# One order of work changed on four engines: the x2 transposes, the o product and the gate product in an attention and expert kernel

## The edit

TensorE's order in the body changes in two stages. In the first, the x2 transposes are taken out between the hidden products 0, 1 and the z product. In the second, the order after hidden products 2 and 3 was gate product, o product; it is now x2 transposes, o product, gate product. ScalarE's copy of x2 moves from behind gelu 1 to between gelu 2 and gelu 3. On VectorE, the attention sum and the sum of the second norm go ahead of the logits, and the mean of the second norm ahead of the shift of the logits. The code ahead of the loop is not changed.

```diff
@@ ScalarE, body
                     hidden(c, 0)
                     hidden(c, 1)
+                if z.exists():
+                    z_copied(z)
+
+                if c.exists():
+                    hidden(c, 2)
                 if b.exists():
                     second_norm_copied(b)
-                if z.exists():
-                    z_copied(z)
-
-                if c.exists():
-                    hidden(c, 2)
+                if c.exists():
                     hidden(c, 3)
@@ VectorE, body
                         run(score_max, s)
                         run(score_shift, s)
+                        run(attention_added, z)
+                        run(second_sum, z)
                         run(gate_logits, b)
                         run(gate_max, b)
-                        run(gate_shift, b)
-                        run(attention_added, z)
-                        run(first_ranks, b)
-                        run(second_sum, z)
-                        run(first_rank, b)
                         if z.exists():
                             norm_mean(1, z)
+                        run(gate_shift, b)
+                        run(first_ranks, b)
+                        run(first_rank, b)
                         run(first_choice, b)
@@ TensorE, body
                     hidden_product(c, 0)
                     hidden_product(c, 1)
-                if b.exists():
-                    if s.exists():
-                        wait(pe, qk_ready, s.m + 1)
-                    else:
-                        wait(pe, route_step, ROUTE_STEPS * (b.m - 1) + 1)
-                    second_norm_transposed(b)
                 if z.exists():
...
                     hidden_product(c, 2)
                     hidden_product(c, 3)
                 if b.exists():
-                    gate_product(b)
+                    if s.exists():
+                        wait(pe, qk_ready, s.m + 1)
+                    else:
+                        wait(pe, route_step, ROUTE_STEPS * (b.m - 1) + 1)
+                    second_norm_transposed(b)
                 if z.exists():
                     if s.exists():
                         wait(pe, soft_shifted, s.m + 1)
                     o_product(z)
+                if b.exists():
+                    gate_product(b)
                 if c.exists():
                     pair_product(c, 0)
```

More of the change, by code:

```diff
@@ L462, in body @@
                     hidden(c, 1)
-                if b.exists():
-                    second_norm_copied(b)
                 if z.exists():
@@ L469, in body @@
                     hidden(c, 2)
+                if b.exists():
+                    second_norm_copied(b)
+                if c.exists():
                     hidden(c, 3)
```

## The program it belongs to

```python
# x: (16 images, 32 rows, 32 wide, 64 channels), float32
n1 = layernorm(x)                                   # over the 64 channels
q, k, v = n1 @ Wq + bq, n1 @ Wk + bk, n1 @ Wv + bv  # q, k: 8 wide, v: 64 wide
x = x + softmax(q @ k.T) @ v                        # within each row of 32
t = x.reshape(16, 1024, 64)
n2 = layernorm(t)
probs = softmax(n2 @ gate_w + gate_b)               # 8 experts
cw = probs where it is one of the two largest, else 0
out = t + sum over e of cw[:, e] * (gelu(n2 @ W1[e] + b1[e]) @ W2[e] + b2[e])
```

## Where the time went without the edit

| | |
|---|---|
| time, median of 3 runs | 399.32 us (397.67 to 399.44) |
| profiled execution: its own time | 399.73 us |
| its span in the trace | 397.9 us |
| TensorE matmul busy | 370.2 us, 93% |
| VectorE busy | 308.7 us, 78% |
| ScalarE busy | 258.2 us, 65% |
| GpSimd busy | 255.2 us, 64% |
| chain that ended last | TensorE 64%, VectorE 14%, issue 11% |
| ScalarE waited for hidden products | 95.5 us |
| VectorE waited for the gate product | 21.0 us |
| VectorE's gy weighting waited for pair products | 22.5 us |

### One profiled run, no edit

One profiled execution on the slowest core, in us unless ns is written; L12 is line 12 of the kernel. 1 busy time (PEld: TensorE's weight loads), 2 busy tenths in 40 slices (PEclk: granted clock), 3 DMA queues, 4 the chain that ended last, 5 costly groups with the idle time before them and its releaser, 6 DMA issues.

```text
span 397.9 us, 8958 instructions
## 1 busy us (share of the span) xinstructions
PE 370.2 (93%) x2928; PEld 175.7 (44%) x2928; DVE 308.7 (78%) x704; ACT 258.2 (65%) x320; POOL 255.2 (64%) x231
## 2 busy tenths in 40 slices
PE   5588959999999999999999999999999999999982
PEld 5366433434444453535445454435453444443331
DVE  2367849978998979797988989797979687868442
ACT  1444975666768767676767787676767575757430
POOL 5767556767667686777677675867775445463533
PEclk9989998999999999999999999999999999999996
DMA  5990063173609090735437190917364361946651
GB/s 112 174 218 11 3 138 77 47 170 105 138 21 222 4 228 11 167 72 138 103 79 161 37 203 3 208 31 168 75 139 103 86 157 33 209 110 133 156 113 26
DMA packets 43946, 43.69 MB, mean 110 GB/s; under 512 B 31632, under 2 KB 35728, under 8 KB 43920
## 3 DMA queue, kind: packets, MB, share of 16 engines
q1 hardware_dynamic: 42736, 43.06, 48.5%
q10 hardware_dynamic: 1184, 0.30, 0.3%
HBM read 38.62 MB, written 4.72 MB: 109 GB/s over the span
## 4 chain that ended last, share of the span: by engine, by line
PE 64%; DVE 14%; issue 11%; DMA 3%; POOL 3%; ACT 1%; SPq 1%; DVEq 1%; POOLq 0%
PE ps_y L890 22%; PE ps_h L890 22%; PE za L890 8%; PE zb L890 6%; PE za L922 3%; DVE gy L733 2%; POOL rstd L306 2%; DVE probs_t L693 2%; PE zb L961 1%; DMA cw_all<-cw_rows 1%; DMA cw_rows<-cw_t 1%; DVE xn L699 1%; DMA resid<-in_x 1%; PE zb L928 1%; DVE resid L714 1%
## 5 line engine op out<-in xcount | busy, mean ns | idle before, releaser
L416 ACT ACTIVATE h<-ps_h,b_col 128x1024 f32<-128x1024 f32 x128 | 138.3, 1110 | 95.6 <-PE ps_h L890 95.5
L334 POOL TENSOR_TENSOR acc<-acc,gy 128x512 f32<-128x512 f32 x96 | 120.8, 1280 | 64.8 <-DVE gy L733 64.7
L890 PE MATMUL ps_y<-h,w_sb 128*64 128x512 f32 x512 | 124.9, 608 | 7.1 <-DVE acc L733 5.0
L890 PE MATMUL ps_h<-x2t,w_sb 64*128 64x512 f32 x512 | 128.7, 618 | 0.7 <-ACT h L416 0.7
L733 DVE SCALAR_TENSOR_TENSOR gy<-ps_y,b_col,cw_all 128x1024 f32<-128x1024 f32 x48 | 61.4, 1279 | 22.7 <-PE ps_y L890 22.5
L890 PEld LDWEIGHTS ps_h<-x2t,w_sb 64*128 64x128 f32 x512 | 43.9, 187 | 71.4 <-issue 64.9
L306 POOL TENSOR_TENSOR rstd<-var,minus_half 128x8 f32<-128x8 f32 x32 | 52.6, 1645 | 32.7 <-DVE var L563 32.7
L890 PEld LDWEIGHTS ps_y<-h,w_sb 128*64 128x64 f32 x512 | 31.8, 136 | 56.1 <-issue 50.5
L299 POOL TENSOR_TENSOR xc<-resid,mean 128x512 f32<-128x512 f32 x32 | 33.0, 1043 | 26.2 <-DVE mean L552 13.7
L693 DVE STREAM_TRANSPOSE probs_t<-probs 32x256 f32<-32x256 f32 x64 | 27.8, 434 | 0.7
L733 DVE SCALAR_TENSOR_TENSOR acc<-ps_y,b_col,cw_all 128x1024 f32<-128x1024 f32 x16 | 20.5, 1283 | 8.9 <-issue 3.9
(11 more groups left out here) (67 smaller groups left out, 455.4 us busy)
## 6 DMA issues: line engine op xcount, KB each, us to landing
cw_all<-cw_rows SPq DMA_DIRECT2D x128, 256.0 KB, 5.8
out<-resid SPq DMA_DIRECT2D x15, 256.0 KB, 6.6
cw_rows<-cw_t SPq DMA_DIRECT2D x64, 8.0 KB, 1.4
w_sb<-in_L_ffn_W SPq DMA_DIRECT2D x3, 256.0 KB, 5.3
resid<-in_x SPq DMA_DIRECT2D x1, 512.0 KB, 4.7
resid<-in_x SPq DMA_DIRECT2D x1, 256.0 KB, 4.2
resid<-in_x ACTq DMA_DIRECT2D x1, 256.0 KB, 4.6
out<-resid SPq DMA_DIRECT2D x2, 128.0 KB, 2.0
```

Source lines behind the costliest of these rows:

```text
L334: pool.tensor_tensor(acc[img.par][:, at], acc[img.par][:, at], gy[:, pair % 2, at], ALU.add)\
L416: nc.scalar.activation(h[:, slot, :], ps_h[:, slot % 2, :], ACT.Gelu, bias=b1_col[:, e:e + 1])\
L890: return nc.tensor.matmul(*args, start=True, stop=True)
```

## On the chip

Change in run time: +1.4%.

The changed kernel takes 404.75 us (median of 6 runs, 403.62 to 405.46) against 398.91 us for the kernel before (median of 6, 397.67 to 399.44). The ratio is 1.0145, 95% interval 1.0122 to 1.0168: 5.8 us slower. The profiled execution of the changed kernel took 403.62 us, the fastest of its six; its span is 401.7 us beside 397.9 us before, so this pair of traces holds 3.8 us of the difference.

What follows compares the result with a forecast made beforehand. TensorE and VectorE were both taken as tight. A later start of VectorE's long stretch, 0.6 us for each of about 14 images, summed to 8 us, giving 407.5 us, range 401.5 to 412.5.

Steps and rivals of the forecast that it cites:

- A slip of 0.6 us: Second stage: transposes and o precede VectorE's long stretch, 0.59 + 1.00 us instead of 1.00 us, delaying its start.
- Nothing gained where the transposes were taken out: First stage on TensorE: the 0.6 us taken out only lengthens its wait for VectorE.
- ScalarE's copy hidden under the o product: Second stage: the copy of x2 goes behind a gelu and is hidden under the o product; no time added.
- 0.6 us for each of 14 images: The slip charged in full for about 14 images in which both stages are full, 8 us.
- nothing for GpSimd's stalls: VectorE's rank steps beside GpSimd's additions and centering: stalls are moved rather than removed, so nothing is added.
- The strongest way to the other side: Logits steps after GpSimd's additions: 0.8 us an image of shift and rank stalls vanish, about 396.5 us; over 0.5% faster: 0.07.

## Afterwards

### Why the prediction was right, and which of its terms were off

The prediction said 407.5 us, slower, range 401.5 to 412.5 us. Measured were 404.75 us against 398.91 us, slower by 5.8 us, inside the range. The sum had said 8 us; the direction and the slip were right, and the price of the slip was too high.

**The main cause.** TensorE and VectorE take turns in holding up the passes. The x2 transposes stood in TensorE's first stage, where in five of eight loop passes TensorE then waited for VectorE anyway. They now stand in the second, ahead of the o product whose result starts VectorE's long run to the end of the image. That run began 5.64 us after the last pair product before and 6.20 us after it now, in the same pass of the two traces, and in every pass of the loop it slipped by 0.5 to 0.7 us. Now TensorE waits for VectorE in all eight. With the transposes alone put back it waited in one of the eight, the chain of work from 105 to 258 us ran on TensorE alone, and the kernel took 400.96 us against 405.04 us for the changed kernel on the same chip. So their place is worth 4.1 us of the 5.1 us by which the changed kernel was slower than before in that comparison. A kernel with the transposes in the second stage, the gate product ahead of o and VectorE's order of before, whose run starts 1.4 us late, took 412.40 us. So the late start costs time without VectorE's new order too.

**A slip of 0.6 us: right.** It was summed as 0.59 us of transposes plus o, instead of the gate, and measured as 0.56 us.

**Nothing gained where the transposes were taken out, because TensorE only waits longer there: right.** In the pass where the z product had waited 0.17 us for VectorE and the pair product 0.34 us, they now wait 0.93 and 0.34 us. But the prediction read this from one pass and took it for all. In the pass before it neither waited; now the pair product does, 0.26 us at 226.42 us.

**ScalarE's copy hidden under the o product: right.** The copy ended at 232.24 us, and the gate product began at 232.29 us, behind an o product that had begun at 231.39 us and that the chain counts with 0.91 us. With the gate ahead of o instead, TensorE stood 0.73 us for the copy in one pass.

**0.6 us for each of 14 images, and nothing for GpSimd's stalls: the step that failed.** The slip does not cost its full length in the loop: putting the transposes back gave 2.1 us over seven periods there, 0.3 us each, since TensorE alone needs 21.80 us a period. And the stalls, VectorE steps held by a GpSimd instruction, were not just moved. In a loop pass before, the shift took 0.57 us, the ranks 0.70 us and the rest step 0.73 us; each takes 0.21 to 0.23 us when GpSimd is quiet, which makes 1.34 us of stalls. After, of these steps and the first choice only the choice is held, at 0.78 us, which makes 0.56 us. (Two other steps, `top_all` and `cw`, are held equally before and after.) Passes alternate, and in the next ones both sums are smaller. That gives back most of the slip's cost, and a loop pass grew by 0.09 us and not by 0.6. In the four written-out passes with an attention sum, GpSimd's centering starts closer behind the mean than in the loop (0.30 us instead of 0.55 us), and with the mean now ahead of the ranks it holds the ranks for 1.04 us. In these four passes the steps shift, ranks, first choice, rest and `top_all` take 9.4 us after and 7.8 us before; before, one of the passes had a large stall of its own, a shift of 1.31 us. There slip and stall add up, and the last six periods grew by 3.52 us. With the transposes back and these stalls still there, the last six periods took 121.10 us: 1.7 us of the 3.5 us are the slip, 1.8 us came with the rest of the change. That the total still fell in the range is partly luck: the loop cost far less than the sum had it, and stalls priced at nothing in the last passes made up for part of that.

**The strongest way to the other side (stalls of 0.8 us vanish, about 396.5 us): half right.** 0.78 us of stalls a pass did vanish in the loop, but the slip and dependent steps that now follow each other without a filler (attention sum, then the second norm's sum 0.78 us after it) used it up; the share of these steps is argued from the rows and was not measured apart. Without the slip, TensorE holds the loop: with the transposes put back the mean period was 21.80 us, only 0.2 us less than before, and the last passes took that back, so the kernel did not get faster.

The stalls fit a rule of the Trainium skill, "SBUF — State Buffer", section "Who interferes with whom": a VectorE instruction with two inputs in SBUF contends with a GpSimd instruction that reads SBUF; one with at most one such input, outside the two-port modes, does not. The traces agree: shift, ranks, choice and rest have two and, where they were held, ended within 0.1 us of GpSimd's instruction, while the logits step, which has one input in PSUM, took 0.23 us beside GpSimd's addition.

**What stays open.** The two traces differ by 3.8 us and the medians by 5.8 us. The changed kernel's profiled execution was the fastest of its six and the profiled one of before was above the slowest of its six, so about 2 us of the difference of medians lie in no trace here. Much of this goes with the clock granted to TensorE: its mean over the span was 0.983 in the profiled execution before and 0.989 in that of the changed kernel. At 0.983 four executions of the kernel before took 399.72 to 400.07 us and one of the changed kernel 404.30 us; at 0.979 four took 400.33 to 400.92 us, and two of the changed kernel 405.19 and 406.27 us. At like clock the difference is thus 4.2 to 5.9 us. The start varies between executions: the acc weighting of image 2 came at 103.28 us after, 103.13 us before and 105.97 us in the trace with the transposes put back, where the clock granted from 20 to 82 us was 0.91 against 0.95 before. That trace is of the slowest of its ten executions (402.90 us), and the gain of 4.1 us shows in its loop and last passes (3.8 us) and not in its span, 401.1 us against 401.7 us. Whether the change makes a late start more frequent was not tried.

### What to carry to other kernels

When two engines take turns in holding up a pipeline, ask of a moved product what it now stands in front of. The same 0.6 us on TensorE cost 4 us more in all ahead of the result that VectorE was waiting for than ahead of a point where TensorE mostly waits itself. Look at more than one pass before calling a wait a rule. A change in order also changes which small steps overlap GpSimd's long ones. The length of the same step when GpSimd is quiet gives an upper bound for these, not the price (3.2 us less of held steps gave 1.3 us here). And look at the loop and at the written-out passes apart, for the same order gave 0.09 us a pass in one and 0.6 us a pass in the other.

### What the runs showed of the hardware

A VectorE step of 64 elements a partition with two inputs in SBUF takes 0.22 us with GpSimd quiet and 1.04 us when a GpSimd tensor operation of 1.04 us begins 0.08 us ahead of it. It then ends within 0.1 us of that operation, as a step that is held until then would. In the changed kernel's trace a GpSimd centering started 0.55 us behind the start of the mean in a loop pass and 0.30 us behind it in all four written-out ones with an attention sum (278.75 and 301.37 us in the first two). Why is open. By the order of the starts, these 0.25 us decide which VectorE step is caught.
